# Six filler matmuls between the first transpositions and the first projections are left out

### What does this kernel compute?

```python
def _L0_xattn_ref(x, context, Wq1, Wk1, Wv1, ...):
    mask0 = 1.0 - jnp.all(x == 0, axis=2, keepdims=True).astype(x.dtype)
    z = _mha(x, x, Wq1, Wk1, Wv1, mask0, causal=True)
    x1 = _layernorm(x + z, ln1_g, ln1_b)
...
def _mha(x, kv, Wq, Wk, Wv, mask, causal):
    m = mask[:, None]
    Q = jnp.einsum('bsd,hdk->bhsk', x, Wq) * m
    K = jnp.einsum('bsd,hdk->bhsk', kv, Wk) * m
    V = jnp.einsum('bsd,hdk->bhsk', kv, Wv) * m
    energy = jnp.einsum('bhsk,bhtk->bhst', Q, K)
    lengths = jnp.sum(energy[:, :, 0, :] != 0, axis=-1)
    energy = jnp.where(cols[None, None, None, :] >= lengths[:, :, None, None], -jnp.inf, energy)
...
```

### Which lines change?

The third digit of FILLERS1 goes from 6 to 0, so that no filler stands between the second transposition of X and the first projection. Everything else, the 8 fillers at the start and all others included, stays as it is.

```diff
 FILLERS1 = (
-    "0060016013032000001000000003010000002000000000000000252000604000000000000000000000000000000200000000"
+    "0000016013032000001000000003010000002000000000000000252000604000000000000000000000000000000200000000"
     "0000000000010000000000000000000000000000000000000000000000000000000000000001020100000310370002000000"
     "000000000061243")
```

### What did one profiled run look like?

One profiled execution on the slowest core, in us unless ns is written; L12 is line 12 of the kernel. 1 busy time (PEld: TensorE's weight loads), 2 busy tenths in 40 slices (PEclk: granted clock), 3 DMA queues, 4 the chain that ended last, 5 costly groups with the idle time before them and its releaser, 6 DMA issues.

```text
span 209.1 us, 5533 instructions; the slowest of 8 cores (207.9 to 209.1 us)
## 1 busy us (share of the span) xinstructions
PE 180.7 (86%) x1921; PEld 123.7 (59%) x1921; DVE 143.8 (69%) x639; ACT 147.6 (71%) x527; POOL 21.1 (10%) x62
## 2 busy tenths in 40 slices
PE   7999899889889979999989877799699998798870
PEld 3566566456656766676657464465399676456550
DVE  0376897679997996867688868896340597466432
ACT  3169995079988996999998531887189599249920
POOL 8000112000111101000000242101100000100011
PEclk9999999999999999999999999999999999999999
DMA  5999999999200000000000000000000000000000
GB/s 104 302 297 252 238 224 304 354 339 343 97 2 3 0 5 0 3 0 5 2 3 3 0 2 0 2 3 5 0 0 3 0 0 3 2 0 3 2 0 24
DMA packets 3488, 15.30 MB, mean 73 GB/s; under 512 B 640, under 2 KB 2176, under 8 KB 2560
## 3 DMA queue, kind: packets, MB, share of 16 engines
q1 hardware_dynamic: 3456, 14.90, 24.5%
HBM read 14.83 MB, written 0.07 MB: 71 GB/s over the span
## 4 chain that ended last, share of the span: by engine, by line
PE 44%; DVE 22%; ACT 18%; issue 9%; POOL 5%; POOLq 0%; DVEq 0%; ACTq 0%
ACT probs L1265 13%; PE turned L973 8%; PE scores L954 8%; PE chain_ps L1015 6%; DVE probs L1362 6%; PE mixed L993 5%; PE turned L898 4%; ACT probs_t L1277 4%; POOL rstd L888 3%; PE scores L1015 2%; DVE stats L1386 2%; DVE X L1413 2%; PE scores L1148 2%; PE turned L1150 2%; PE scores L939 2%
## 5 line engine op out<-in xcount | busy, mean ns | idle before, releaser
L1265 ACT ACTIVATE probs<-probs,minus_max 128x256 f32<-128x256 f32 (+1 forms) x176 | 85.6, 490 | 19.0 <-DVE minus_max L1362 18.9
L973 PE MATMUL turned<-ident_in,probs 128*128 128x128 f32 x336 | 49.3, 279 | 3.9 <-ACT probs L1265 2.3
L973 PEld LDWEIGHTS turned<-ident_in,probs 128*128 128x128 f32 x336 | 36.4, 141 | 14.2 <-issue 9.4
L1277 ACT ACTIVATE probs_t<-turned 128x512 f32<-128x512 f32 (+1 forms) x62 | 33.7, 562 | 2.6 <-PE turned L973 2.4
L1265 ACT ACTIVATION_READ_ACCUMULATOR probs<-probs,minus_max 128x1 f32 x176 | 33.8, 192 | 0.0
L898 PE MATMUL turned<-filler 128*128 128x384 bf16 x117 | 27.8, 351 | 1.2 <-POOL filler L859 1.2
L1362 DVE CUSTOM_DVE_ANT_0 probs<-scores,bias 128x256 f32<-128x256 f32 x64 | 23.5, 419 | 5.6 <-PE scores L954 5.5
L884 POOL TENSOR_TENSOR variance<-moments,eps 128x1 f32<-128x1 f32 x21 | 4.0, 192 | 166.2 <-DVE moments L1388 166.2
L1373 DVE COPY probs_t<-turned 128x512 f32<-128x512 f32 (+1 forms) x26 | 17.6, 677 | 2.7 <-PE turned L973 2.5
L1362 DVE CUSTOM_DVE_ANT_0 probs<-scores,zeros 128x256 f32<-128x256 f32 x48 | 17.6, 417 | 2.1 <-PE scores L954 2.1
L898 PEld LDWEIGHTS turned<-filler 128*128 128x128 bf16 x117 | 11.9, 106 | 8.4 <-issue 3.7
(11 more groups left out here) (227 smaller groups left out, 278.3 us busy)
## 6 DMA issues: line engine op xcount, KB each, us to landing
bias<-in_bias SPq DMA_DIRECT2D x4, 2048.0 KB, 31.4
w_l<-in_w_l SPq DMA_DIRECT2D x2, 1024.0 KB, 14.0
rows<-in_rows SPq DMA_DIRECT2D x1, 1728.0 KB, 15.8
rows<-in_rows SPq DMA_DIRECT2D x1, 448.0 KB, 6.6
w_l<-in_w_l SPq DMA_DIRECT2D x1, 384.0 KB, 14.7
w_l<-in_early SPq DMA_DIRECT2D x1, 320.0 KB, 5.2
w_l<-in_early SPq DMA_DIRECT2D x1, 192.0 KB, 3.5
w<-in_w SPq DMA_DIRECT2D x1, 192.0 KB, 17.4
```

Source lines behind the costliest of these rows:

```text
L973: last = pe.transpose(turned[:, half, q * S + c * P:q * S + (c + 1) * P], probs[gi % 2][:, 2 * half + q, c * P:(c + 1) * P], ident[:, :])
L1265: last = act.activation(out, out, ACT.Exp, bias=minus_max_of(a, s, m, slice(pos, pos + 1)), scale=-1.0, accum_out=sums[s][:, head(a, m, po ...
L1277: act.activation(kept_part(probs_t[gi % 2][:, part * 512:(part + 1) * 512], a, s), kept_part(turned[:, part, :], a, s), ACT.Copy).then_inc ...
```

### How long did it take before?

| what | value |
|---|---|
| median of 3 runs | 210.94 us (210.7 to 211.28) |
| the profiled execution | 210.94 us, its longest span 209.1 us |
| spans of cores 0 to 7 | 208.5, 208.4, 208.2, 209.0, 209.1, 207.9, 207.9, 207.9 us |
| busy on core 4 | TensorE 86%, ScalarE 71%, VectorE 69% |
| fillers of 384 columns on core 4 | 117, 27.8 us |
| chain of waits, share by engine | PE 44%, DVE 22%, ACT 18%, issue 9%, POOL 5% |

### What was predicted before the run?

The prediction took TensorE alone as the path at the kernel's start; 1.3 us won there against 0.8 and 0.4 us lost to a slow clock came to about zero, so 210.8 us, range 210.1 to 211.6.

### Did it help?

The kernel now needs 0.65% more time.

The kernel after the change takes 212.27 us (median, 212.08 to 212.47) against 210.82 us before: ratio 1.0065, 95% interval [1.0046, 1.0084], slower by 1.45 us between the medians.

A forecast was written before the change was run, and what follows sets the result against it.

The forecast's parts named there:

- a sum for the slowest core before: Start of the kernel, core 4: -1.3 + 0.8 + 0.4 us, about zero, hence 210.8 us expected.
- The six fillers lie on the path of a core at 1.2 GHz and cost nothing where the weights land late: Before the projections: six fillers take 2.13 us on core 4; on core 0 they cost nothing, weights arriving until 6.41 us.
- The slowest core gains 1.3 us at the start of the projections: First projections on core 4: start moves from 6.87 to 5.6 us, at most 1.3 us gained; kernel gains about 0.5 us.
- The slow clock costs 0.8 us in the projections and the lengths product and about 0.4 us in the later block of six fillers: Core staying at 1.2 GHz: projections and lengths product cost about 0.2, 0.2, 0.4 us more; later fillers 1.9 instead of 1.14 us.
- The slow stretch ends there: After the later six fillers: the sum has no further term for a slow clock.
- A core at 1.2 GHz whose weights also land late pays the whole stretch, 0.8 us more, 211.8 us: Projections starting at 6.41 us, weights as late as core 0's: whole slow stretch paid, 0.8 us more, 211.8 us; slower 0.18.
- the strongest way to the other side: Start of the projections: a 1.2 GHz core with weights as late as core 0's, 0.8 us more, 211.8 us.
- A core that is at the full clock stays there: Idle wait before the projections: slow clock priced only for cores still at 1.2 GHz, no term for a fall.

### Why was the prediction wrong?

The main cause of the measured outcome: without the six fillers TensorE stands idle between the second transposition and the first projections, and its clock rises to 2.4 GHz later, or falls back. On the slowest core of the kernel after the change it rose at 12.8 us, where the latest core before had 7.2 us, and the rows between the first projection and the first exponential cost 1.9 us more, against 0.66 us won at their start. With a start of 20 instead of 8 fillers, which has every core at the full clock before the gap, leaving the six out gained 0.34 us (212.72 to 212.38 us) instead of losing 1.45 us. Leaving out six more fillers further on, behind the lengths product, put the rise off to as late as 17.2 us and brought 214.07 us.

The prediction was a sum for the slowest core before: 1.3 us won at the start of the projections, 0.8 us and 0.4 us lost to a slow clock, about zero in all. The step that failed is this sum, in all three of its parts, because it was made for one core with early weights and ended too soon. Point by point:

- *The six fillers lie on the path of a core at 1.2 GHz and cost nothing where the weights land late.* Right for the first half: in the trace after, the two cores that had the full clock early and kept it start the projections at 5.50 and 5.86 us and end at 207.5 and 208.0 us, the first of them below every core before. On the cores with late weights the fillers did not only cost nothing, they were worth something: see the last point.
- *The slowest core gains 1.3 us at the start of the projections.* This term was the most mis-sized: it measured 0.66 us on the slowest core after against the slowest before (6.21 against 6.87 us). 1.3 us was the distance to the copy of the turned tile; the weights landed later than that on this core, at 6.08 us.
- *The slow clock costs 0.8 us in the projections and the lengths product and about 0.4 us in the later block of six fillers.* Nearly right: from the first projection to the product after the length mask it took 3.89 us before and 5.29 us after, 1.40 us more, against an expected 1.2 us. The parts are 0.22 us (keys), 0.31 us (queries), 0.47 us (lengths) and 0.40 us (the later six fillers, which now end after the length mask is made and so set the next start).
- *The slow stretch ends there.* Left at nothing without a reason, and wrong. The clock came at 12.8 us, after the first score products had begun, and from the product after the mask to the first exponential it cost 0.48 us more (2.08 against 1.60 us). The measured sum is then -0.66 + 1.40 + 0.48 = +1.22 us at the first exponential (13.58 against 12.36 us). Of this 1.15 us is left at the last matmul, and the span of the slowest core is longer by 1.3 us, so nearly all of the loss is made in the first 13.6 us.
- *A core at 1.2 GHz whose weights also land late pays the whole stretch, 0.8 us more, 211.8 us.* That was named as the strongest way to the other side, with "slower" at a chance of 0.18, though it is the case that sets the time. The clock's rise and the landing of the weights differ from core to core, and the slowest of eight decides. In the four executions after the change the slowest spans were 210.4, 210.7, 210.4 and 210.3 us, on cores 7, 5, 6 and 7; only the first of them was traced, and there it is such a core. The sum should have been made for this meeting of the two. Its price too was short, by the 0.48 us above.
- *A core that is at the full clock stays there.* The prediction priced the slow clock only for cores still at 1.2 GHz, and so took this for granted. It was wrong: after waits of 1.56 and 1.17 us for weights two cores fell to half at 8.1 us for 3.4 us, and ended at 209.4 and 209.2 us. In the traced execution they don't set the time.

The Trainium skill, in "TensorE: Matmul & The Clock Gate", Part 1, says that the engine's array is at half clock by default and that activity releases it. The trace agrees: every core starts its fillers 0.32 us apart, and has them 0.16 us apart once its clock has risen. The Trainium skill's same page, in the section "HAM oscillation", tells of waits for DMA of some 3 to 5 us after which the engine is back at half clock. Here two cores were back at half after waits of only 1.56 and 1.17 us, and the measurement decides.

### What carries over to other kernels?

A filler that seems to cost its own length on the slowest core may be what ends the slow pace there: price its removal by what TensorE does until the clock comes, to the end of the slow stretch, and not only by the row itself. With several cores, build the sum for the worst meeting of what varies among them (here the moment of the rise and the landing of the first weights), since each execution can have another slowest core. If fillers stand over a wait, look both whether the engine is at full pace before them and how long the wait is. Where every core was at full pace and waited 0.43 us for a copy, leaving them out gained 0.34 us; where two cores at full pace waited over 1.1 us for weights, their clock fell.

### What did the runs show of the hardware that was not expected?

The first rise to full clock differs widely among cores that do the same work: 4.1 to 7.2 us in the kernel before, all with their first matmul at 1.21 us. The Trainium skill ("TensorE: Matmul & The Clock Gate", What you observe) gives about half a microsecond to either side from run to run; here the spread over eight cores is 3.1 us, and the measurement decides. The clock also fell on a core that had done matmuls for much of the time: on core 1 after the change TensorE was busy for 1.33 of the 2.0 us before the fall. And the wait before the projections doesn't decide alone. After the change core 3 waited 0.80 us and kept its clock, cores 1 and 5 waited 1.56 and 1.17 us and lost it; with six more fillers left out behind the lengths product, another core waited only 0.43 us and lost it at 7.3 us. What else decides is open.
